# Graph attention with a layer norm on eight cores: later loads held back behind landed ones, and the last row group stored whole

## The diff under test

SyncE no longer issues its first loads one behind the other. The third slice of x and Wq is issued when both transfers of the first have landed, and the fourth, with everything behind it on the queue, when the second has landed. At the end SyncE stores the last row group as whole rows once both halves are scaled, and ScalarE's own store is gone.

```diff
             sp.dma_start(xt_s[:, 0], xw[0][:, 0:ROWS]).then_inc(xt0_in, 16)
             sp.dma_start(wq_s[:, 0], xw[0][:, ROWS:]).then_inc(wq0_in, 16)
             for c in range(1, C):
+                if c == 2:
+                    sp.wait_ge(xt0_in, 16)
+                    sp.wait_ge(wq0_in, 16)
+                if c == 3:
+                    sp.wait_ge(xw_in[0], 16)
                 sp.dma_start(xw_s[:, c], xw[c]).then_inc(xw_in[c - 1], 16)
             sp.dma_start(bias_c[:], biases).then_inc(bias_in, 16)
...
             sp.wait_ge(scaled, 1)
-            sp.dma_start(out_t[:, G - 1, HALVES[0]], y[:, G - 1, HALVES[0]]).then_inc(out_stored, 16)
+            sp.wait_ge(last_scaled, 1)
+            sp.dma_start(out_t[:, G - 1], y[:, G - 1]).then_inc(out_stored, 16)
             sp.wait_ge(out_stored, 16 * G)
-            sp.wait_ge(last_stored, 16)
...
                            scale=rs[:, G - 1:G]).then_inc(last_scaled, 1)
-            act.wait_ge(last_scaled, 1)
-            act.dma_start(out_t[:, G - 1, HALVES[1]], y[:, G - 1, HALVES[1]]).then_inc(last_stored, 16)
-            act.wait_ge(last_stored, 16)
```

More of the change, by code:

```diff
@@ L147, in gnn_attention @@
         adj_in = [sem(f"adj_in{k}") for k in range(ADJ_SLOTS)]
-        out_stored, last_stored = sem("out_stored"), sem("last_stored")
+        out_stored = sem("out_stored")
         xt_hi, xt_lo = sem("xt_hi"), sem("xt_lo")
```

## The computation

```
q = x @ Wq.T + bq                      # x is 4096 x 512
k = key @ Wk.T + bk
v = value @ Wv.T + bv
scores = (q @ k.T) / sqrt(4096) * adj
scores = where(abs(scores) < 1e-5, -1e9, scores)
h = softmax(scores) @ v
out = layernorm(x + h @ Wm.T + bm)     # over the 512 columns
```

## The kernel as it stood

| | us |
|---|---|
| median of 3 runs | 231.27 (231.26 to 231.66) |
| the profiled execution's own time | 231.18 |
| its span, slowest of 8 cores | 229.5 (cores 228.7 to 229.5) |
| TensorE busy in the span | 223.7 (97%) |
| VectorE, ScalarE busy | 192.9 (84%), 118.6 (52%) |
| granted clock of TensorE, by core | 0.996 to 1.000 |

### One profiled run, no edit

The page is one execution under the profiler, slowest core; times in us unless marked ns, Lnnn a source line. Parts: engine busy times, 40 slices in busy tenths (PEclk is TensorE's granted clock), DMA queues, the critical chain, the costliest instruction groups (busy, mean ns, idle before and its releaser), DMA issues.

```text
span 229.5 us, 2555 instructions; the slowest of 8 cores (228.7 to 229.5 us)
## 1 busy us (share of the span) xinstructions
PE 223.7 (97%) x996; PEld 186.2 (81%) x996; DVE 192.9 (84%) x209; ACT 118.6 (52%) x134; POOL 20.4 (9%) x16
## 2 busy tenths in 40 slices
PE   8999999999999999999999999999999999999991
PEld 8788888888888888888888888888888888888880
DVE  3579989796199999998899999999999999843762
ACT  3258796553167756753414765655555566311422
POOL 0002300000000000000013006600000000005031
PEclk9999999999999999999999999999999999999998
DMA  7899983006999898893502941505150000000013
GB/s 154 283 307 347 330 284 139 4 0 197 267 311 328 274 220 240 218 245 94 172 0 75 269 146 62 175 8 167 27 176 0 0 3 0 0 0 0 3 69 114
DMA packets 10429, 32.74 MB, mean 143 GB/s; under 512 B 817, under 2 KB 1201, under 8 KB 8370
## 3 DMA queue, kind: packets, MB, share of 16 engines
q1 hardware_dynamic: 10274, 32.45, 47.7%
q10 hardware_dynamic: 144, 0.13, 0.2%
HBM read 31.53 MB, written 1.05 MB: 142 GB/s over the span
## 4 chain that ended last, share of the span: by engine, by line
PE 96%; DVE 1%; issue 1%; POOL 0%; POOLq 0%; ACT 0%; ACTq 0%
PE bank L258 30%; PE bank L257 30%; PE bank L256 30%; PE bank L269 2%; PE bank L277 1%; PE bank L281 1%; PE bank L285 1%; PE bank L266 1%; PE bank L349 0%; PE bank L345 0%; PE bank L342 0%; DVE y L748 0%; DVE stats L756 0%; POOLq L85 0%; POOL rs L521 0%
## 5 line engine op out<-in xcount | busy, mean ns | idle before, releaser
L256 PE MATMUL bank<-qp_h,hi 128*128 128x512 f32 x128 | 49.8, 389 | 0.0
L257 PE MATMUL bank<-qp_l,hi 128*128 128x512 f32 x128 | 49.8, 389 | 0.0
L258 PE MATMUL bank<-qp_h,lo 128*128 128x512 f32 x128 | 49.8, 389 | 0.0
L256 PE MATMUL bank<-p_h,hi 128*128 128x512 f32 x124 | 48.2, 389 | 0.0
L257 PE MATMUL bank<-p_l,hi 128*128 128x512 f32 x124 | 48.2, 389 | 0.0
L258 PE MATMUL bank<-p_h,lo 128*128 128x512 f32 x124 | 48.2, 389 | 0.0
L534 DVE TENSOR_TENSOR lo<-raw,hi 128x1024 fp32r<-128x1024 f32 x34 | 41.9, 1240 | 0.1
L386 ACT ACTIVATE hi<-raw 128x1024 fp32r<-128x1024 f32 x34 | 35.4, 1046 | 5.4 <-DMA raw<-keyT_in 5.4
L443 ACT ACTIVATE mag<-t_s 128x1024 f32<-128x1024 f32 (+1 forms) x17 | 17.2, 1011 | 34.6 <-DVE t_s L603 34.6
L459 ACT ACTIVATE p_h<-t_s 128x1024 fp32r<-128x1024 f32 (+1 forms) x17 | 17.2, 1010 | 32.7 <-PE bank L258 32.6
L603 DVE TENSOR_TENSOR t_s<-bank,adj_s 128x1024 f32<-128x1024 f32 (+1 forms) x17 | 19.7, 1157 | 10.7 <-DMA adj_s<-adj_in 6.8
(11 more groups left out here) (101 smaller groups left out, 250.9 us busy)
## 6 DMA issues: line engine op xcount, KB each, us to landing
raw<-keyT_in SPq DMA_DIRECT2D x8, 1024.0 KB, 10.9
adj_s<-adj_in SPq DMA_DIRECT2D x8, 1024.0 KB, 8.6
raw<-value_in SPq DMA_DIRECT2D x8, 1024.0 KB, 6.8
xw_s<-xw_in SPq DMA_DIRECT2D x3, 512.0 KB, 7.9
wk_s<-Wk_in SPq DMA_DIRECT2D x4, 256.0 KB, 9.0
raw<-WmT_in SPq DMA_DIRECT2D x1, 1024.0 KB, 17.0
raw<-Wv_in SPq DMA_DIRECT2D x1, 1024.0 KB, 9.1
y<-x_in SPq DMA_DIRECT2D x1, 1024.0 KB, 7.2
```

Source lines behind the costliest of these rows:

```text
L256: pe.matmul(dst, ah, bh, start=start, stop=False, skip_group_check=True)
L257: pe.matmul(dst, ah, bl, start=False, stop=False, skip_group_check=True)
L258: return pe.matmul(dst, al, bh, start=False, stop=stop, skip_group_check=True)
```

## A guess before measuring

The prediction took TensorE to bound the kernel. From 231.27 us it subtracted 0.3 for the hole ahead of the second slice and 0.25 for the joined store, giving about 230.75 us, range 230.3 to 231.4.

## On the chip

Run time went up by 0.53%.

The changed kernel takes 232.21 us, median of 7 runs (231.88 to 234.11), against 231.21 us for the kernel before (7 runs, 231.02 to 231.66). The ratio of the two is estimated at 1.0053, with a 95% interval of 1.0031 to 1.0076 (the two medians alone would give 1.0043): it is slower, by 1.0 us. The forecast was 0.5 us faster. The spread of its runs is over 2 us, where it was 0.6.

What follows compares the result with a forecast made beforehand.

Steps and rivals of the forecast that it cites:

- TensorE bounds the kernel and only its holes count: Whole kernel: TensorE is busy 223.7 of 229.5 us, so a load counts only where TensorE stands still for it.
- The first slice brought nothing: Start of the kernel: no gain from the first slice, since the matmuls on noise end after it is split.
- the second slice would land one to two us earlier: Start, landing at 8.48 us before: sharing DMA engines with the first slice alone, it should land one to two us earlier.
- the hole of 0.3 us ahead of the second slice would close: TensorE's wait for slice two on the slowest core, 0.19 + 0.12 us: closes, and all that follows moves up.
- slices three and four would still land in time: Held loads at the start: still in time, each slice being wanted 2.7 us after the one before it.
- joining the two halves of the last store saves 0.25 us: End of the kernel: both halves are ready nearly together, so one whole-row store saves about 0.3 us, 0.25 in the sum.
- The way to the slower side: Late issue delays Wk and key blocks; key block 1 2 us later stalls TensorE about 1.4 us: about 232.1 us; slower: 0.12.
- The argument against it: Why late loads were held unlikely: held loads free bandwidth for what is wanted first; the queue moves the same bytes in order.

## Review

### Why the prediction was wrong

**The main cause.** The held loads cost the time, and what the traces show of it is that a load issued only when another has landed reached TensorE too late. With the two waits alone and the old stores the kernel took 232.62 us, against 231.22 without them. In the changed kernel the fourth slice of x and Wq landed at 12.76 us on the mean of eight cores, and at 11.60 before. TensorE wants it split into two parts by about 14.7 us, and splitting takes about 2, so it had one us to spare on the mean. On core 2, the slowest before, TensorE lost 0.82 us ahead of that slice and 0.51 ahead of Wk, where it had lost nothing. With only the fourth slice and all behind it held the kernel took 232.07 us, and with the same wait moved behind the fourth slice 231.37. That is about half of the loss. The other half stays open: with only the third slice held behind the first the kernel took 232.06 us, and in its one profile the holes ahead of the fourth slice and of Wk came to at most 0.35 us together on the cores at full clock.

**That TensorE bounds the kernel and only its holes count** held. From the first score matmul to the last matmul's start it was 195.87 us in both kernels (195.99 on one core after); nearly the whole difference lies ahead of and behind that. The first slice brought nothing, as forecast (its first matmul started at 5.84 us on the mean of eight cores before and at 5.90 after), though not for the given reason on every core: the noise did not always last until it was split, as on core 1 before, where TensorE stood still for 0.78 us ahead of it.

**That the second slice would land one to two us earlier, once the third and fourth did not compete with it** is the step that failed first. Held or not, it landed at about the same time: on the mean of eight cores at 8.20, 7.88, 7.81, 8.12 and 7.83 us in five profiles in which the third slice was not held, and at 8.04, 7.74 and 7.71 in three in which it was, on single cores anywhere between 6.7 and 9.4 (a landing is read from when ScalarE, having waited for it, begins to round). The gain is 0.1 us (7.97 against 7.83), less than the profiles differ among themselves. The prediction took it that all queued slices share the DMA engines at once. On core 2 before, slices two to four landed at 8.48, 9.98 and 11.72 us, one behind another, and taking away what stood behind the second did not bring it forward: what stood behind took little from what stood ahead. The Trainium skill, page "DMA: Bandwidth & Descriptors", section "Queues, rings and completion order", says that each DMA engine takes the descriptors of a queue in the order of its ring; by that rule nothing behind the second slice could delay it much. These landing times agree with that.

**That the hole of 0.3 us ahead of the second slice would close** failed with it (0.56 us when the matmuls of the first slice are counted from their start, of which only 0.2 could be put down to the second slice's landing). In the profile of the changed kernel it closed, but for 0.1 us, on the four cores where that slice landed between 6.9 and 8.0 us, and it was 0.48, 0.91, 1.22 and 2.33 us on the others. On three cores of the kernel before it had been only 0.12 to 0.14 us too. The metric takes the slowest of eight, so closing it on four is worth nothing. The mean core span rose by only 0.4 us (229.54 against 229.16), while the median of the slowest core's span rose by 0.9 (from 229.5 to 230.4), and cores over 230 us went from 1 in 144 to 12 in 56.

**That slices three and four would still land in time** is the step that cost the time. The third did in the changed kernel (9.75 us on the mean, 10.16 before); the fourth did not. The step counted when each slice is wanted, 2.7 us after the one ahead, but not what a chained load costs: the landing is waited out, and then the queue fills again from nearly nothing. From the landing of the second slice to that of the fourth it was 4.7 us on the mean of eight cores, and 3.4 before. On the slowest core the fourth slice was issued at about 9.4 us and landed at 14.84, and from 10 to 12 us the queue moved 8 and 66 GB/s where it had moved 310 and 347. The Trainium skill, page "DMA: Bandwidth & Descriptors", section "Anatomy of one DMA", puts a fixed cost of about 2 us on a transfer of the GpSimd path, most of it waiting until the last byte is confirmed. The stores here, on SyncE's queue, took 2.0 us for 256 KB with the moving of the bytes in it, so their fixed part is smaller. One fixed cost of that page for the link ahead of the fourth slice, as an estimate, is 2 us. The slack of that slice was about one us, and its landing moved by 1.2 us on the mean.

**That joining the two halves of the last store saves 0.25 us** (the sum's term; the rows were said to show 0.3) held in direction and size, as far as the noise lets one say: alone it gave 230.91 us against 231.23, and 4.76 us on the mean from the last matmul's start to the end, where kernels with the two stores had 4.97 to 5.16. The interval of the ratio (0.9969 to 1.0009) does not exclude that it gains nothing.

**The way to the slower side** was named as late loads, and given a chance of 0.12, with key block 1 as the wait that would bite. Late loads it was, but first the fourth slice. Key block 1 did come 1.8 us later on core 7, where TensorE, late itself, lost 0.09 us to it; with the two waits and the old stores two cores lost 0.7 and 0.6 us there, of the 1.4 named. So that route is real, and the smaller one: with the fourth slice issued at once and only what is behind it held, the kernel took 231.37 us. The argument against it, that the queue moves the same bytes in the same order, missed that the order was kept but not the time: what a dry queue could have moved meanwhile is lost.

### What to carry to other kernels

Before holding a load back behind a landing, work out its new landing time as issue plus a whole round trip on an empty queue (here 4.1 to 5.5 us for 512 KB at the start of the kernel, 4.7 on the mean of eight cores) and compare that with when its consumer wants it, core by core; the loads with slack were held here at a cost within the noise (231.37 us against 231.23), the fourth slice was not. On one queue, loads that stood behind an urgent one took little from it here (0.1 us), so holding them bought little. Where the metric is the slowest of eight cores, read the spread of the cores: a change that helps half of them and delays one can be a loss, as here.

### What the runs showed of the hardware

- A queue that has run dry comes back slowly. With the fourth slice issued at about 9.4 us, when the third (landed at 10.66) was nearly all moved, one core moved 8 GB/s from 10 to 11 us, 66 from 11 to 12, with its DMA engines already counted as busy, and 270 only from 12 to 13. It was shorter elsewhere: core 6 of the same profile moved 49 GB/s from 8 to 9 us and 266 in the next.
- On that core TensorE worked at full clock until about 8.0 us, stood still for 2.08 us, and ran from 11 to 13 us at a granted clock of 0.50, the 1.2 GHz level. The twelve matmuls of the second slice then took 4.43 us instead of 2.72, so a hole of 2.1 us cost 1.7 more. Other cores stood still for 0.86, 0.93 and 1.50 us at the start and kept the full clock. This was one core of one execution, and it does not explain the median. Nor is it shown to come of the held loads: in three executions of the kernel before a single core had the same mean granted clock of 0.987 and a span of 231.3 or 231.4 us.
- The landing time of the same 512 KB load at the start ranged from 6.7 to 9.4 us between cores and executions. The two ends of that range can be neighbours: 9.39 us on core 0 and 6.95 on core 1, 9.25 on core 7 and 6.95 on core 6. The Trainium skill, page "HBM Reference", section "Specifications (TRN2)", says that the two cores of a pair share the bandwidth of one memory domain; that such neighbours divide it unevenly at the start would fit. The traces bear it out in part: in the 32 pairs (cores 0 and 1, 2 and 3, and so on) of eight profiles the mean of the two landing times stays between 7.5 and 8.3 us while the two differ by up to 2.4, and in 28 of them the core whose x of the first slice was rounded later had its second slice earlier. No run separated the neighbours.
